# Moving products between VectorE, POOL and ScalarE in the scan and attention stages of a Mamba, FFN and attention layer

## The diff under test

In the scan stage every group's product of h and C is made by POOL, and the copy to `carry` by ScalarE in place of VectorE; VectorE signals the end of the scan by a semaphore increment after a drain. In the attention stage the V products with even index are made by POOL, those with odd index by VectorE.

```diff
@@ -645,32 +645,23 @@
                              data1=inp_all[gi].rearrange("p a b -> p (a b)"),
                              initial=0.0, op0=ALU.mult, op1=ALU.add))
                     r.drain("ve")
-                    hd = r.op("ve", lambda e, hb=hb, idx=idx: e.tensor_copy(
+                    hd = r.inc("ve", "c_ve")
+                    h_done[key] = hd
+                    r.wait("act", "c_ve", hd)
+                    r.op("act", lambda e, hb=hb, idx=idx: e.activation(
                         out=self.carry[:, idx:idx + G],
-                        in_=h_all[hb][:, :, TQ - 1]), inc="c_ve")["c_ve"]
-                    h_done[key] = hd
-                    r.drain("ve")
-                    hc_eng = "ve" if (dd * NG + ng) % 2 == 0 else "gp"
-                    if hc_eng == "gp":
-                        r.wait("gp", "c_ve", hd)
-                        if dd + ng > 0:
-                            r.wait("gp", "c_pe", ymm_done.get(keyp2, 0))
-                        hc = r.op("gp", lambda e, hb=hb, nbase=nbase:
-                                  e.tensor_tensor(
-                                      out=hc_all[hb], in0=h_all[hb],
-                                      in1=cbc[:, nbase:nbase + G, :],
-                                      op=ALU.mult), inc="c_gp")["c_gp"]
-                        hc_done[key] = ("c_gp", hc)
-                    else:
-                        if dd + ng > 0:
-                            r.wait("ve", "c_pe", ymm_done.get(keyp2, 0))
-                        hc = r.op("ve", lambda e, hb=hb, nbase=nbase:
-                                  e.tensor_tensor(
-                                      out=hc_all[hb], in0=h_all[hb],
-                                      in1=cbc[:, nbase:nbase + G, :],
-                                      op=ALU.mult), inc="c_ve")["c_ve"]
-                        r.drain("ve")
-                        hc_done[key] = ("c_ve", hc)
+                        in_=h_all[hb][:, :, TQ - 1], func=AF.Copy),
+                         inc="c_act")
+                    r.drain("act")
+                    r.wait("gp", "c_ve", hd)
+                    if dd + ng > 0:
+                        r.wait("gp", "c_pe", ymm_done.get(keyp2, 0))
+                    hc = r.op("gp", lambda e, hb=hb, nbase=nbase:
+                              e.tensor_tensor(
+                                  out=hc_all[hb], in0=h_all[hb],
+                                  in1=cbc[:, nbase:nbase + G, :],
+                                  op=ALU.mult), inc="c_gp")["c_gp"]
+                    hc_done[key] = ("c_gp", hc)
                     sem, val = hc_done[key]
                     r.wait("pe", sem, val)
                     for n in range(G):
@@ -1066,16 +1057,32 @@
                 jb = jg % 2
                 if jg >= 2:
                     r.wait("ve", "c_pe", osum_j[jg - 2])
-                cv = r.op("ve", lambda e, b=b, jg=jg, jb=jb: e.tensor_tensor(
-                    out=ot[jb][0:U],
-                    in0=vm[b][0:U, 2 * jg:2 * jg + 2, :].unsqueeze(2)
-                    .broadcast_to([U, 2, 16, 64]),
-                    in1=am[b][0:U, :, 2 * jg:2 * jg + 2]
-                    .transpose([0, 2, 1]).unsqueeze(3)
-                    .broadcast_to([U, 2, 16, 64]),
-                    op=ALU.mult), inc="c_ve")["c_ve"]
-                r.drain("ve")
-                r.wait("pe", "c_ve", cv)
+                eng = "gp" if jg % 2 == 0 else "ve"
+                if eng == "ve":
+                    cv = ("c_ve", r.op("ve", lambda e, b=b, jg=jg, jb=jb:
+                                       e.tensor_tensor(
+                        out=ot[jb][0:U],
+                        in0=vm[b][0:U, 2 * jg:2 * jg + 2, :].unsqueeze(2)
+                        .broadcast_to([U, 2, 16, 64]),
+                        in1=am[b][0:U, :, 2 * jg:2 * jg + 2]
+                        .transpose([0, 2, 1]).unsqueeze(3)
+                        .broadcast_to([U, 2, 16, 64]),
+                        op=ALU.mult), inc="c_ve")["c_ve"])
+                    r.drain("ve")
+                else:
+                    r.wait("gp", "c_ve", a_done[m])
+                    if jg >= 2:
+                        r.wait("gp", "c_pe", osum_j[jg - 2])
+                    cv = ("c_gp", r.op("gp", lambda e, b=b, jg=jg, jb=jb:
+                                       e.tensor_tensor(
+                        out=ot[jb][0:U],
+                        in0=vm[b][0:U, 2 * jg:2 * jg + 2, :].unsqueeze(2)
+                        .broadcast_to([U, 2, 16, 64]),
+                        in1=am[b][0:U, :, 2 * jg:2 * jg + 2]
+                        .transpose([0, 2, 1]).unsqueeze(3)
+                        .broadcast_to([U, 2, 16, 64]),
+                        op=ALU.mult), inc="c_gp")["c_gp"])
+                r.wait("pe", cv[0], cv[1])
                 if jg == 0 and m >= 2:
                     r.wait("pe", "c_act", ev_done.get(m - 2, 0))
                 for jj in range(2):
```

## The computation

```python
# Mamba block, 2048 channels, 16 states each
decay = jnp.exp(dt[..., None] * A)
inp = dt[..., None] * Bm[:, :, None, :] * xb[..., None]
def step(h, t):
    dc, ic, c = t
    h = dc * h + ic
    y = jnp.einsum('bdn,bn->bd', h, c)
    return (h, y)
...
# attention block: Q, K, V are viewed as (n, s, heads, 64) and transposed
scores = jnp.einsum('nqhd,nkhd->nhqk', Q, K) * scale
attn = jax.nn.softmax(scores, axis=-1)
out = jnp.einsum('nhql,nlhd->nqhd', attn, V)
```

## Baseline

| what | value |
|---|---|
| time before, median of 2 runs (lowest, highest) | 7760.31 us (7708.15, 7812.47) |
| the profiled execution: its time | 7714.34 us |
| the profiled execution: span of its slowest core | 7712.7 us |
| DVE (VectorE) busy | 3604.0 us, 47% |
| PE (TensorE matmul) busy | 2568.7 us, 33% |
| POOL (GpSimd) busy | 1722.1 us, 22% |
| ACT (ScalarE) busy | 1332.8 us, 17% |
| L1069, V times weight on VectorE | 128 products, 293.4 us |
| L659 and L668, h times C on POOL and on VectorE | 256 each, 543.2 and 313.8 us |

### Its profile

How to read it: one execution, slowest core, us unless ns; L and a number is a source line. 1 busy time by engine, 2 the same in 40 slices (tenths; PEclk the granted TensorE clock), 3 DMA queues, 4 the chain that set the end, 5 groups by cost and what they waited for, 6 DMA issues and landing times.

```text
span 7712.7 us, 36097 instructions; the slowest of 8 cores (7667.6 to 7712.7 us)
## 1 busy us (share of the span) xinstructions
PE 2568.7 (33%) x9120; PEld 928.3 (12%) x9120; DVE 3604.0 (47%) x3188; ACT 1332.8 (17%) x1770; POOL 1722.1 (22%) x908
## 2 busy tenths in 40 slices
PE   3211113311113311113311112005885434446878
PEld 1000001100001100001100000002332111112333
DVE  0466663366654366664366665401113677665111
ACT  1122121222221221221222121022121101110210
POOL 1144442044442044443044443110000000000000
PEclk8555556755556755555755555557997666667999
DMA  7200003200001200001200001694232000001224
GB/s 111 49 0 0 0 0 46 63 0 0 0 0 25 63 0 0 0 0 25 63 0 0 0 0 22 102 118 74 57 69 49 0 0 0 0 0 14 63 48 106
DMA packets 691340, 226.20 MB, mean 29 GB/s; under 512 B 680122, under 2 KB 680253, under 8 KB 687552
## 3 DMA queue, kind: packets, MB, share of 16 engines
q1 hardware_dynamic: 555552, 168.14, 9.4%
q0 software_dynamic: 135584, 55.76, 6.4%
HBM read 241.73 MB, written 37.88 MB: 36 GB/s over the span
## 4 chain that ended last, share of the span: by engine, by line
DVE 42%; PE 21%; DMA 11%; issue 10%; POOL 7%; ACT 6%; DVEq 2%; SPq 0%; POOLq 0%; ACTq 0%; PEldq 0%
DVE AR L642 15%; PE ps L895 6%; DVE AR L636 5%; POOL AR L623 5%; PE ps L865 5%; DVE AR L1069 4%; DVE AR L1032 4%; ACT AR L613 4%; DVE AR L691 2%; DVE AR L1025 2%; POOL AR L659 2%; DVE AR L490 2%; PE ps L999 2%; PE ps L301 2%; DMA AR<-ip_bf 2%
## 5 line engine op out<-in xcount | busy, mean ns | idle before, releaser
L678 PE MATMUL ps<-AR 128*128 128x512 bf16 x1024 | 518.0, 609 | 3243.2 <-DVE AR L668 2115.7
L623 POOL TENSOR_TENSOR AR<-AR 128x1024 f32<-128x1024 f32 x512 | 1076.2, 2122 | 785.5 <-DVE AR L591 785.5
L642 DVE TENSOR_TENSOR_SCAN AR<-AR 128x1024 f32<-128x1024 f32 x512 | 1173.6, 2292 | 38.8 <-issue 1.6
L659 POOL TENSOR_TENSOR AR<-AR 128x1024 bf16<-128x1024 f32 x256 | 543.2, 2122 | 2104.4 <-DVE AR L648 2104.4
L613 ACT ACTIVATE AR<-AR 128x511 f32<-128x511 f32 x1024 | 675.3, 712 | 1800.5 <-DVE AR L648 1792.5
L636 DVE TENSOR_TENSOR AR<-AR 128x2 f32<-128x2 f32 x512 | 419.7, 820 | 1046.7 <-POOL AR L623 881.0
L678 PEld LDWEIGHTS ps<-AR 128*128 128x128 bf16 x1024 | 69.9, 104 | 3689.7 <-issue 3689.7
L865 PE MATMUL ps<-AR 128*128 128x512 bf16 x2048 | 459.4, 384 | 122.4 <-DVE AR L336 111.4
L895 PE MATMUL ps<-AR 128*128 128x512 bf16 x2048 | 449.5, 383 | 14.6 <-DMA AR<-w2s 14.6
L902 DVE TENSOR_SCALAR AR<-ps,AR 128x1024 f32<-128x1024 f32 x32 | 43.0, 1344 | 862.0 <-PE ps L895 862.0
L1084 PE MATMUL ps<-AR 128*128 128x512 bf16 x512 | 206.4, 549 | 571.8 <-DVE AR L1069 571.8
(11 more groups left out here) (92 smaller groups left out, 2651.3 us busy)
## 6 DMA issues: line engine op xcount, KB each, us to landing
AR<-w1s SPq DMA_DIRECT2D x128, 256.0 KB, 3.1
AR<-w2s SPq DMA_DIRECT2D x32, 1024.0 KB, 6.8
AR<-ip_bf SPq DMA_DIRECT2D x96, 256.0 KB, 2.9
AR<-bc_hbm SPq DMA_DIRECT2D x4, 4096.0 KB, 13.8
AR<-op_bf SPq DMA_DIRECT2D x24, 512.0 KB, 4.4
X<-x_fm SPq DMA_DIRECT2D x1, 8192.0 KB, 28.4
AR<-in_proj_w POOLq DMA_DIRECT2D x32, 256.0 KB, 5.1
ip_bf<-AR SPq DMA_DIRECT2D x32, 256.0 KB, 3.0
```

What stands on the lines that cost most here:

```text
L623: e.tensor_tensor(out=inp_all[gi], in0=v[b].unsqueeze(1) .broadcast_to([128, G, TQ]), in1=bbc[:, nbase:nbase + G, :], op=ALU.mult), inc="c ...
L642: e.tensor_tensor_scan(out=h_all[hb].rearrange("p a b -> p (a b)"), data0=dec_all[gb].rearrange("p a b -> p (a b)"), data1=inp_all[gi].rea ...
L659: e.tensor_tensor(out=hc_all[hb], in0=h_all[hb], in1=cbc[:, nbase:nbase + G, :], op=ALU.mult), inc="c_gp")["c_gp"]
L678: e.matmul(self.bank(b, TQ), self.ident[:], hc_all[hb][:, n, :], start=(ng == 0 and n == 0), stop=(ng == NG - 1 and n == G - 1)),
```

## A guess before measuring

The prediction took the kernel, where changed, as bound by a chain passing between POOL and VectorE, not either engine's total. Scan stage +211 us and attention +136 make +347 on 7714 to 7760: about 8090 us, between 7960 and 8230.

## Timing with the edit

Run time went up by 4.6%.

The kernel after takes 8073.15 us (8048.17 to 8103.46, 11 runs), that before 7716.33 us (7700.79 to 7812.47, 10 runs). The ratio is 1.0457, with a 95% interval of 1.0433 to 1.0481: 4.6% slower. The spread of the eight cores' spans is 8029.0 to 8057.5 us, so no single core is the cause.

A forecast was written before the change was run, and what follows sets the result against it.

The forecast's parts named there:

- serial chain of 7.2 us: Scan stage: input to seed add 2.29, add 0.25, scan 2.29, handoff 0.3, product 2.1; 14.4 us for two groups, not 13.57.
- the sum of +347 us: Whole kernel: +211 us in the scan stage and +136 in attention, on 7714 to 7760 us.
- POOL's program order: Scan stage: product k stands between inputs k and k+1 on POOL, so input k+1 waits for scan k; no steps overlap.
- the seed add that took 1.92 us: Scan stage before: seed add held until POOL ends; taken to show that attention's VectorE products wait while POOL works.
- +211 us: Scan stage: a channel block goes from 57.8 to 61.1 us, +3.3 us for each of 64 blocks.
- the border between two blocks: Scan stage: 3.5 us of a 57.8 us channel block lies at its border, and 3.5 is added again after.
- +136 us: Attention stage: a slice's products go from 19.6 to about 28 to 29 us, +8.5 us for each of 16 slices.
- 2 x 2.12 = 4.24 us: Attention stage: time of one V product on POOL, by elements.
- 19.6 us of products alone: Attention stage before: eight VectorE products a slice, one every 2.45 us, with the four matmuls (1.87) behind.
- The alternation itself: Attention stage: POOL and VectorE products take turns, 4 x (4.24 + 2.3) = 26.2 us, plus handoffs and buffer waits.
- worth 0.2 us off VectorE: Scan stage: the carry copy leaving VectorE gives 0.2 us, already in the 7.2 us group sum.

## Looking back

### Why the prediction was right, and where its sizes were off

**The main cause.** A product on POOL takes longer than the same product on VectorE, and the two engines don't work at the same time on these tiles, so the longer time is added in full. The product h*C of a group takes 2.12 us on POOL and 1.23 us on VectorE; 256 of them moved, 256 x 0.89 = 228 us. With the scan part of the change alone the kernel took 7965 us, and with that placement undone and the carry copy left on ScalarE 7747, 218 us less. The V product takes 3.67 us on POOL when nothing holds it and 2.29 us on VectorE; 64 moved, 64 x 1.38 = 88 us of the 107 by which the attention stage grew. With the attention part alone the kernel took 7837 us, 110 more than before. Before, too, two groups in 13.57 us were nearly the sum of their large steps: 2.12 + 4.19 + 2 x 2.29 + 1.23 = 12.12. After, it is 4 x 2.12 + 2 x 2.29 = 13.06 of 14.46. The small steps and handoffs are nearly the same, 1.45 and 1.40 us. The chain of waits had the two engines in turn from the start, and a lower busy time of VectorE (3604 to 2674 us) bought nothing.

**Forecast: slower, 8090 us, because each group becomes a serial chain of 7.2 us.** Measured 8073 against 7716 us, and a group of 7.23 us. The time is inside the range of 7960 to 8230, and the sum of +347 us is close to the 353 (by the ratio) to 357 (by the medians) measured. That closeness is partly luck: the scan stage was put 37 us too low and the attention stage 29 too high, and the two misses cancel.

**The reason given for the serial chain is not what keeps the steps apart.** The prediction named POOL's program order: the product of group k stands ahead of the input of group k+1, "So input k+1 can no longer run before scan k has ended, and no two steps overlap". The first half is true of the kernel after, but lifting the order doesn't bring the overlap. With the inputs recorded first and all work on the same engines, the scan did start beside POOL's input product, but took 4.13 us instead of 2.29 and ended 2.14 us after POOL. The group came to 6.68 us, 0.55 less than 7.23, and the kernel to 7813 us. Had order been what kept the steps apart, 6770 to 7290 us was to be expected. So order costs handoffs, 0.55 us a group or 260 us of the kernel, and exclusion keeps the rest serial. The prediction had applied exclusion to the attention stage, from the seed add that took 1.92 us instead of 0.16, but hadn't asked whether the scan is held as well. The trace of before can't show that: all its 512 scans took 2.29 us. The Trainium skill, SBUF — State Buffer, section "Who interferes with whom", says that a VectorE instruction with two SBUF inputs contends with a GpSimd (POOL) instruction that reads SBUF, and that the order of issue decides who blocks. The 4.13 us of a scan behind a POOL product agree with it.

**The scan stage was sized at +211 us and measured +248.** The group was 7.23 and not 7.2 us, and the border between two blocks was taken to stay at 3.5 us. A block grew from 57.78 to 61.67 us: 8 x 7.23 - 4 x 13.57 = 3.56 in its groups and the other 0.32 at its border. 64 x 3.88 = 248.

**The attention stage was sized at +136 us and measured +107.** Two terms were off. The POOL product was put at 2 x 2.12 = 4.24 us by its elements, and takes 3.67: the time by element of the product that reads f32 doesn't carry over to this one, which reads bf16 (2.07 against 1.79 ns). And the new phase, with its last matmuls, was compared with 19.6 us of products alone; from first product to eviction the old phase was 21.1 us, the new one 27.4. The alternation itself was right. With four buffers in place of two, so that POOL never waited for the matmuls, its four products still took 22.78 us, and the phase 26.5: 0.9 of the 6.3 us were waits for a buffer, the rest the slower product and the turns.

**The carry copy was counted as worth 0.2 us off VectorE, and costs a little.** With the copy alone moved to ScalarE the kernel took 7747 us, ratio 1.0022 (0.9993 to 1.0051), which doesn't tell it from before. But the scan stage was longer on all eight cores, by 30 us on average, because the decays of the next group stand behind the copy: two groups took 13.66 us instead of 13.57. That is more than the move gives at each handoff: in the kernel after, POOL starts 0.34 us after the scan's end, where before it was 0.45. So of the 248 us of the scan stage about 30 belong to the copy and the rest to the products.

**What stays open.** The reverse move, every product h*C on VectorE, gave 63 us where at least 216 were expected. The group shrank from 6.78 to 6.41 us, but at the border between two blocks, which POOL had used for inputs, it became idle (its wait there is 10.30 us). More input buffers, or inputs held back for the border, were not tried, nor the kernel before with the inputs recorded first.

### What to carry to other kernels

Before work moves from VectorE to POOL, ask whether the two ever run at the same time: where a short VectorE instruction shows a duration that ends with POOL's, they take turns, and the price of the move is the difference of the two durations, in full, whatever the busy shares say (here 0.89 forecast and 0.85 us measured for a product). Recording the work in another order then doesn't bring overlap, but it can hide the handoffs: here 0.55 us a group, 260 us of the kernel. And look at what the other engine does in the stretches of small steps between two blocks: here the reverse move left POOL idle there, and lost most of its gain by it.

### What the runs showed of the hardware that was not expected

- A scan of 128x1024 f32 from two on-chip tiles takes 2.29 us alone, and 4.13 us in the whole change with the inputs recorded first, where a POOL product starts 0.13 us ahead of it.
- A VectorE operation that reads PSUM and one on-chip tile isn't held. In the kernel before, L686 takes its usual 0.75 us while POOL works from 1076.83 to 1081.03 us. The product behind it, L691, reads two on-chip tiles, and takes 2.62 us; in the kernel after, where POOL is idle at that point, it takes 0.69:

```profile
1076.83 4.20 POOL L623 TENSOR_TENSOR AR<-AR 128x1024 f32<-128x1024 f32 x2
...
1078.14 0.75 DVE L686 SCALAR_TENSOR_TENSOR AR<-AR,ps 128x512 f32<-128x512 bf16 x1 [3.59 <-PE ps L678]
1078.96 2.62 DVE L691 TENSOR_TENSOR AR<-AR 128x512 bf16<-128x512 f32 x1
```

- The hold works both ways, by who starts first. In the attention stage of the kernel after, a POOL product that started 0.06 us behind a VectorE product took 5.76 us instead of 3.67; one that started 1.38 us ahead took 3.67, and the VectorE product 4.44 instead of 2.29.
- A held instruction gets its turn between two POOL instructions that follow at once. In the whole change with the inputs recorded first, the seed add that started at 1104.54 ended at 1106.59, when POOL's next product had its start (1106.53).
- A held instruction counts as busy. VectorE's busy time was 4328.7 us with the inputs recorded first and 2674.0 in the kernel after, for the same instructions.
